# Interaction tower: fewer visits of the top layers, moved row turns, and a store that is not waited for

## What was changed

All 38 units of the top layers now come at every fourth step (steps 3, 7, 11, ...), three or four in one visit, where before most steps held one; in the last chunk its own first layer is dealt in the same way, four units at a time. The turns move to even steps that follow a burst or a visit. Row 4 is turned at step 2 for its use at step 10, row 7 at step 20 rather than 19, row 8 at 28 rather than 27, and row 3 of the next chunk at 54 rather than 53. In the last block the targets are taken in the order 1, 2, 3, 0, 4 to 9. In the stream of SyncE, `store_y` no longer waits for its transfer to land (that wait is now `free_y`, almost a chunk later), row 4 goes ahead of the wait for `z_last`, and the third and fourth loads of `qp` come behind rows 7 and 8.

```diff
--- before.py
+++ after.py
@@ -31,7 +31,9 @@
 WAYS = 4
 QT = 2
 
-GROUPS = [(n, m) for n in range(BLOCKS) for m in range(n + 1)]
+
+LAST_TARGETS = [1, 2, 3, 0, *range(HOT + 2, BLOCKS)]
+GROUPS = [(n, m) for n in range(BLOCKS) for m in (LAST_TARGETS if n + 1 == BLOCKS else range(n + 1))]
 NG = len(GROUPS)
 FIRST = [n * (n + 1) // 2 for n in range(BLOCKS)]
 
@@ -101,9 +103,9 @@
 assert SPLIT_BY[-1] + SPLIT_AFTER[-1] == PIECES
 
 
-TURN_STEP = {4: 3, 5: 7, 6: 12, 7: 19, 8: 27, 9: 36}
-FIRST_TURN_STEP = {3: 2, 4: 7, 5: 12, 6: 17, 7: 23, 8: 30, 9: 38}
-NEXT_TURN_STEP = {0: 40, 1: 49, 2: 51, 3: 53}
+TURN_STEP = {4: 2, 5: 6, 6: 12, 7: 20, 8: 28, 9: 36}
+FIRST_TURN_STEP = {3: 2, 4: 6, 5: 10, 6: 16, 7: 22, 8: 30, 9: 36}
+NEXT_TURN_STEP = {0: 38, 1: 48, 2: 50, 3: 54}
 
 
 def turns_at(step, first, last):
@@ -112,10 +114,10 @@
 
 
 
-LOOK_UP_STEP = {19: 0, 20: 1, 24: 2, 25: 3, 41: 4, 42: 5, 45: 6, 46: 7}
+LOOK_UP_STEP = {19: 0, 20: 1, 24: 2, 25: 3, 39: 4, 40: 5, 43: 6, 44: 7}
 BUILD_LEAD = 3
 BUILD_AFTER = {step - BUILD_LEAD: f for step, f in LOOK_UP_STEP.items()}
-MASK_AFTER = {21: 0, 26: 1, 43: 2, 46: 3}
+MASK_AFTER = {21: 0, 26: 1, 41: 2, 45: 3}
 OH_RING = 2
 
 
@@ -145,13 +147,11 @@
     return part
 
 
-MLP_PART = dealt(MLP_UNITS, [(step, 0 if step % 4 == 2 else 2 if step % 4 == 3 and step < 17 else 1) for step in range(3, 34)]
-                 + [(step, 1) for step in range(35, NG) if step % 4 in (0, 3)])
-LAST_PART = dealt(MLP_UNITS, [(step, 0 if step % 4 == 2 else 2) for step in range(3, 28)])
+MLP_PART = dealt(MLP_UNITS, zip(range(3, NG, 4), (4, 3, 4, 3, 4, 3, 4, 3, 4, 4, 0, 2)))
+LAST_PART = dealt(MLP_UNITS, zip(range(3, 28, 4), MLP_DEPTH))
 OWN_FROM = 28
 EARLY = [(n, k) for k in range(ZT - 1) for n in range(H1T)]
-EARLY_PART = dealt(EARLY, [(step, 0 if step % 4 == 2 or step == 49 else 2 if step in (29, 33, 37, 41, 53) else 1)
-                           for step in range(OWN_FROM, NG - 1)])
+EARLY_PART = dealt(EARLY, [(step, H1T) for step in range(OWN_FROM + 3, NG, 4)])
 assert all(keep_step(k) <= step for step in EARLY_PART for n, k in EARLY_PART[step])
 for part in MLP_PART, LAST_PART:
     assert all(n >= H1T for step in range(keep_step(Z_TWICE), NG) for n, k in part[step])
@@ -299,6 +299,8 @@
             def store_y(c):
                 sp.wait_ge(mlp_kept, (c + 1) * MLP_ITEMS)
                 sp.dma_start(t_out[c], y[:, :]).then_inc(y_out, FULL)
+
+            def free_y(c):
                 sp.wait_ge(y_out, (c + 1) * FULL)
                 sp.sem_inc(y_free, 1)
 
@@ -353,16 +355,19 @@
                     if not last:
                         load_qp(c + 1, 0)
                         load_qp(c + 1, 1)
+                    load_s(c, 4)
                     sp.wait_ge(z_last, c)
                     load_dense(c)
-                    for n in range(HOT + 2, 7):
-                        load_s(c, n)
-                    if not last:
-                        load_qp(c + 1, 2)
+                    if c > 1:
+                        free_y(c - 2)
+                    load_s(c, 5)
+                    load_s(c, 6)
                 load_s(c, 7)
+                if c > 0 and not last:
+                    load_qp(c + 1, 2)
+                load_s(c, 8)
                 if not last:
                     load_qp(c + 1, 3)
-                load_s(c, 8)
                 load_s(c, 9)
                 if c + 2 < CHUNKS:
                     load_ids(c + 2)
@@ -371,6 +376,7 @@
                         load_s(c + 1, n)
                 if c > 0:
                     store_y(c - 1)
+            free_y(CHUNKS - 2)
             store_y(CHUNKS - 1)
             sp.wait_ge(y_out, CHUNKS * FULL)
 
@@ -438,7 +444,7 @@
                 n, m = GROUPS[g]
                 if not first or g >= 2:
                     pe.wait_ge(mul_done, c * NG + g - 1)
-                if m == 0:
+                if g == FIRST[n]:
                     slot = S_SLOT[n]
                     pe.wait_ge(s_in[slot], (c * S_USES[slot] + S_RANK[n] + 1) * (P // EMB) * FULL)
                 if first:
```

## The computation

```python
e = jnp.stack([tbl_0[ids[:, 0]], ..., tbl_39[ids[:, 39]]], axis=1)   # (2048, 40, 32)
iidx, jidx = jnp.triu_indices(40, k=1)
z = jnp.einsum('bpd,pde,bpe->bp', e[:, iidx], M, e[:, jidx])         # (2048, 780)
h = jnp.concatenate([z, dense_ctx], axis=1)                          # (2048, 796)
h = jnp.maximum(h @ W_top1 + b_top1, 0.0)                            # 512
h = jnp.maximum(h @ W_top2 + b_top2, 0.0)                            # 256
y = h @ W_top3                                                       # 1
```

## Where the time went without the edit

| what | value |
|---|---|
| three runs | 817.74, 818.97, 820.16 us |
| the profiled execution, its own time / its span | 817.12 us / 814.9 us |
| granted TensorE clock, share of full speed | 0.969 |
| PE / DVE / ACT / POOL busy | 683.0 / 587.6 / 207.6 / 494.8 us |
| VectorE product, 440 of them (page, part 5) | 1171 ns each |
| indirect gathers on GpSimd, 512 of them (page, part 5) | 966 ns each |
| one chunk, 458.20 to 548.70 us | 90.5 us: PE 81.7, DVE 67.4, POOL 61.0 busy |

### Profiler output for the unedited kernel

The page is one execution under the profiler, slowest core; times in us unless marked ns, Lnnn a source line. Parts: engine busy times, 40 slices in busy tenths (PEclk is TensorE's granted clock), DMA queues, the critical chain, the costliest instruction groups (busy, mean ns, idle before and its releaser), DMA issues.

```text
span 814.9 us, 16564 instructions
## 1 busy us (share of the span) xinstructions
PE 683.0 (84%) x6160; PEld 469.8 (58%) x6160; DVE 587.6 (72%) x607; ACT 207.6 (25%) x460; POOL 494.8 (61%) x516
## 2 busy tenths in 40 slices
PE   2436656888999899988999899988999899999998
PEld 1324334556665576655666676656666566566665
DVE  3567875687788677776787677776778677776774
ACT  2224510312241132313241132314141132311101
POOL 6777633457774777377773777377764777475000
PEclk9997777999999999999999999999999999999999
DMA  7578663355333534354333533254434533353110
GB/s 209 167 224 253 206 197 85 88 139 150 95 104 105 156 80 110 82 160 121 105 106 97 162 76 107 77 169 110 118 93 123 148 88 111 86 160 92 40 39 1
DMA packets 87181, 98.58 MB, mean 121 GB/s; under 512 B 17464, under 2 KB 68416, under 8 KB 86976
## 3 DMA queue, kind: packets, MB, share of 16 engines
q1 hardware_dynamic: 70720, 89.09, 34.7%
q0 software_dynamic: 16384, 8.42, 7.4%
HBM read 76.40 MB, written 21.05 MB: 120 GB/s over the span
## 4 chain that ended last, share of the span: by engine, by line
PE 51%; DMA 20%; DVE 13%; issue 8%; SPq 7%; ACT 1%; DVEq 0%; ACTq 0%
PE t_ps L448 18%; PE z_ps L462 17%; DMA s_rows<-HL 11%; PE mlp_ps L482 8%; DVE prod L681 8%; SPq L296 6%; DMA S<-s_rows 4%; PE hot_ps L433 4%; DVE picked L671 2%; DMA stage<-in_m 2%; DVE W L651 2%; DMA out_y<-y 2%; SPq L281 1%; PE turn_ps L418 1%; PE mlp_ps L497 1%
## 5 line engine op out<-in xcount | busy, mean ns | idle before, releaser
L390 POOL DMA_INDIRECT E<-in_tbl,idx x512 | 494.6, 966 | 253.3 <-issue 153.8
L681 DVE TENSOR_TENSOR prod<-t_ps,X 128x1024 f32<-128x1024 f32 (+1 forms) x440 | 504.4, 1171 | 182.0 <-PE t_ps L448 108.8
L448 PE MATMUL t_ps<-S,W 128*128 128x256 f32 x1680 | 303.3, 310 | 100.6 <-DVE prod L681 37.4
L448 PEld LDWEIGHTS t_ps<-S,W 128*128 128x128 f32 x1680 | 233.3, 196 | 193.8 <-DVE prod L681 85.6
L462 PE MATMUL z_ps<-prod,picks 128*32 128x256 f32 x3360 | 223.5, 397 | 0.1
L462 PEld LDWEIGHTS z_ps<-prod,picks 128*32 128x32 f32 x3360 | 106.4, 112 | 88.2 <-issue 22.1
L482 PE MATMUL mlp_ps<-z,stage 128*128 128x256 f32 x392 | 112.7, 384 | 1.7 <-ACT h L590 1.1
L567 ACT ACTIVATE X<-turn_ps 128x256 f32<-128x256 f32 x80 | 30.7, 384 | 202.7 <-PE turn_ps L421 161.1
L482 PEld LDWEIGHTS mlp_ps<-z,stage 128*128 128x128 f32 x392 | 63.2, 191 | 5.8 <-ACT h L590 3.7
L433 PE MATMUL hot_ps<-oh,T 128*128 128x256 f32 x240 | 46.9, 321 | 21.6 <-DVE oh L665 15.7
L433 PEld LDWEIGHTS hot_ps<-oh,T 128*128 128x128 f32 x240 | 35.5, 198 | 32.5 <-issue 25.0
(11 more groups left out here) (36 smaller groups left out, 127.2 us busy)
## 6 DMA issues: line engine op xcount, KB each, us to landing
S<-s_rows SPq DMA_DIRECT2D x320, 128.0 KB
s_rows<-HL SPq DMA_DIRECT2D x80, 256.0 KB
stage<-in_m SPq DMA_DIRECT2D x26, 480.0 KB, 5.4
E<-in_tbl,idx POOLq DMA_INDIRECT x512
qp<-qp_rows SPq DMA_DIRECT2D x32, 256.0 KB, 3.4
stage<-in_w SPq DMA_DIRECT2D x1, 1792.0 KB, 8.4
z<-in_hot SPq DMA_DIRECT2D x1, 1024.0 KB, 5.0
dense<-in_dense SPq DMA_DIRECT2D x8, 128.0 KB, 4.0
```

Source lines behind the costliest of these rows:

```text
L390: pool.indirect_dma_start(out=E[:, e % E_RING, bt, s * EMB:(s + 1) * EMB], out_offset=None, in_=tables[f], in_offset=bass.IndirectOffsetOn ...
L448: last = pe.matmul(t_ps[:, (g + par) % 2, a, :], W[:, end - P:end], S[:, S_SLOT[n], a, :], start=True, stop=True)
L681: nc.vector.tensor_tensor(prod[:, g % PROD_RING, 0:size, :], t_ps[:, (g + par) % 2, 0:size, :], X[:, x_slot(m, par), :].unsqueeze(1).broad ...
```

## Forecast, written ahead of the run

It took a loop between TensorE and VectorE to set the pace: 5.5 us from it plus 3 from late rows, less 2 lost, is 6.5 us a chunk; over 7 chunks 45 us, giving 774 us, range 756 to 797.

## Timing with the edit

New time over old: 0.9595, so faster.

The kernel after takes 786.63 us (median of four runs, 784.23 to 788.03), the kernel before 819.57 us on the same chip: ratio 0.9595, interval 0.956 to 0.963, so 32.9 us less. Forecast were 774 us, with a range of 756 to 797.

The account below looks back on a forecast made before the run.

Parts of the forecast that it names:

- 38.5 us from the loop: In steady chunks TensorE and VectorE wait on each other in turn, which sets the pace; shortening this gives 5.5 us a chunk.
- The unit in the loop: A top-layer unit of 0.60 us between last transform and burst; moved where products run beside it, 0.4 us a cycle gained.
- one cycle, of 6.15 us: Four steps of a steady chunk, read as about 6.15 us and counted 13.75 times a chunk.
- Late rows: TensorE waited 8.0 us in two chunks, at rows 4 and 7, behind SyncE's transfers; 3 of 4 us a chunk return.
- The loss set against the gain: GpSimd's gathers, about 81 us of a chunk, and row 3's later turn may lose some 2 us a chunk.
- The other side: Four-unit visits starve VectorE once per cycle, 0.5 us each, and rows 7 and 8 stall TensorE: about 835 us, chance 0.03.

## Review

### Why the prediction was right, and where its sum was not

**The main cause.** The kernel became 32.9 us faster because several orders were changed together, and no one of them gives it. Each put back alone in the kernel after gives: the visits of the top layers 805.1 us, the steps of four look-ups and two masks 807.0, the order of SyncE's transfers 795.3, the steps of the turns 783.2, against 786.6 with all. So the visits carry 18.5 us, the look-ups 20.4, the transfers 8.6 and the turns nothing. Those runs were not made beside the kernel after; by the ratios to the kernel before, which ran beside each, the shares are 16.6, 17.3 and 5.4 us, and 6.1 us lost for the turns. The visits carry this only together with the rest: alone in the kernel before they gave 825.9 us, ratio 1.0023 (0.9981 to 1.0064). The traces show where the time was gained: over chunks 1 to 6, 16.8 us in steps 10 to 17, where TensorE had waited 14.8 us for row 4 and no longer waits; 16.1 us in steps 42 to 49, where a look-up had held the burst; and 5.5 us in the last chunk. The three stretches between give 2.6 us, and the boundaries take 11.5.

**What was luck.** The forecast of 774 us is 12.6 us below the measured time and the range holds it, but the terms don't match. The largest, 38.5 us from the loop, didn't come by the cause that it gave; 16 us of look-ups, which it left out, and gains of the visits in places that it didn't name stand where it was.

**The unit in the loop: right to look there, wrong that it would pay by itself.** The forecast took 0.4 us in each cycle of four steps as gained, 5.5 us a chunk, because a unit of 0.60 us stood between the last transform and the burst. It also named fewer turns between float32 and fp32r, which no run prices. With the visits alone, chunk 1, in which the clock never fell before or with them, took 87.8 us for 88.4: 0.6 us. The three stretches of steps 18 to 41 took 37.6 us, as before. They held 22 units in place of 16, so the visits made room for six units of 0.43 us by the chain of waits, an estimate of 2.6 us. That room becomes time only where the units were taken from, and there other waits stood: in the first stretch those for row 4, which grew from 14.8 to 21.5 us, and in steps 42 to 49 the look-up. That these two held back the gain is read from the traces; visits together with only one of the other orders were not tried. VectorE's idle time moved rather than fell: ahead of products and tails together it was 194.6 us for 187.3. The step of the forecast that failed is that it read one cycle, of 6.15 us, and multiplied it by 13.75, though the stretches had different limits; 13.75 such cycles make 84.6 us, and the chunk took 90.5.

The clock took a part too, which the forecast didn't have. With the visits alone ten stretches and boundaries of chunks 1 to 6 had half clock in them, for two before; the eight more, at 1.5 us each (15.7 us for 14.2 in steps 42 to 49), make an estimate of 12 us. But since chunk 1 gained only 0.6 us at full clock, the clock doesn't explain why 5.5 us a chunk stayed away.

Even in the full change the visits work elsewhere than forecast. Of the 19.0 us between the spans with and without them, 5.4 lie in the last chunk, whose own first layer they deal anew (5.0 us with the visits alone), 5.0 in the inner stretches of chunks 1 to 6, and 7.0 at two boundaries where the program jumps back and TensorE idled 4.51 and 3.85 us in place of 2.71 and 2.43. Why the visits shorten this wait stays open.

**The look-ups: not in the forecast at all.** TensorE fetches rows of small tables by a short look-up, and VectorE must mask one result before the next look-up may begin. Steps 42 to 49 took 14.2 us before and 11.6 after; six times 2.6 us is 16 us. With only the look-ups put back the stretch took 14.3 us at full clock and 15.9 where half the clock was granted in it, which was so in five of six chunks; before, in none. So the clock is an estimated 8 of the 20 us of that run, and 16 us is the better figure for the change. At full clock VectorE worked 10.9 us with the look-ups back and 10.6 in the kernel after, so it isn't load but waiting. A look-up ahead of the burst of step 45 waited 0.80 us (before) to 1.25 us (look-ups put back) for a mask queued behind a product, and the burst and the next products with it. All such waits fell from 6.0 us to 1.1. The diff showed these steps moved by two; the prediction doesn't name them. Whether the step of the look-ups or that of the masks does it was not tried apart, nor were the look-ups moved alone in the kernel before.

**Late rows: right mechanism, too large.** The forecast read 4 us of wait a chunk and took 3 us as returned, 21 us over seven chunks, by the order of SyncE's transfers. The waits did fall by that much, from 26.1 to 5.2 us. But that order alone took away 13.7 us of wait, and the time it carries is about 11.5 us in the kernel before (ratio 0.9866, 0.9795 to 0.9937) and 5 to 9 us in the kernel after. The rest of the waits went with the steps of the turns: with the old ones TensorE waits 14.1 us for rows, and steps 10 to 17 take 81.1 us for 72.2 over six chunks. The order of the transfers removed no time in steps 26 to 33, although its waits for row 7 went: 13.0 us with and without. A wait of one engine for one cause is not the time that its removal gives.

**The loss set against the gain: near in size, by another cause.** The forecast held back 2 us a chunk, 14 us, for GpSimd's gathers and the later turn of row 3. GpSimd still waited 70.0 us for turns, and no run shows that it set the pace. What was lost is the boundary, 11.5 us over six. Four turns stand there within twelve steps, each right behind a burst, and VectorE stood for ScalarE's two copies ahead of its product. With the old turn steps the six boundaries take 140.7 us, but the inner stretches lose 14.2 us. With the product ahead of the tails the kernel took 784.0 us: the wait moved to the transforms and to later rows. So neither gives the 11.5 us for nothing. About 5 of them are an estimate of what half clock costs there. That 14 us were held back and 11.5 lost is chance.

**The other side.** That visits of four units would starve VectorE was given 835 us; its sum, 0.5 us over 96 cycles less 21 us for the rows, gives 846. With the visits alone, 825.9 us is no change within its interval, and the stretch with eight units did grow from 11.6 to 13.1 us. In the whole change, where it takes 13.0, it is more than paid back. Row 7, turned a step later, caused no wait in chunks 1 to 7.

### What to carry to other kernels

Cut a loop body into stretches by an instruction that recurs in it, and ask of each stretch what limits it, before multiplying one cycle by the count. When work is moved from stretch B to stretch A, check that B can run faster without it; here a look-up that waited for VectorE, and rows that came late, stood in B. Compare stretches at the same granted clock, or the clock is taken for an effect of the edit. Small instructions that need an answer from another engine should be placed where nothing critical is behind them: four look-ups of half a us, with two masks, were worth some 16 us.

### What the runs showed of the hardware

TensorE's granted clock fell to half at the boundary of four of the six chunks after, and in one before. The timeline of TensorE in the kernel after, at the place where the loop jumps back:

```profile
341.71 0.59 PE L454 MATMUL t_ps<-S,W 128*128 128x256 f32 x3
345.01 1.60 PE L454 MATMUL t_ps<-S,W 128*128 128x256 f32 x7 [2.71 <-issue]
346.54 2.56 PE L468 MATMUL z_ps<-prod,picks 128*32 128x256 f32 x22
```

Seven transforms take 1.60 us, where they take 1.07 at 607.48 us of the same trace. The granted clock is 0.60 over them and 0.57 over the burst, so that most of both had the lower of the two levels, 1.2 GHz, after 2.71 us in which TensorE waited for nothing that the profile shows. This idle time comes where the program jumps back. The Trainium skill, "Runtime: NRT & Kernel Launch", section "Instruction fetch mechanics", says that a taken branch breaks the sequential prefetch of instructions; the trace agrees in place, and no run here took the loop away. It is 2.11 us in the kernel before, and up to 4.51 us with the visits put back.

At two other boundaries the burst came at half clock (3.57 and 3.27 us for 1.93) after a wait of 1.39 or 1.40 us for VectorE; at the five more of this kernel with the same wait, that behind chunk 0 among them, it did not. What a low stretch costs is seen in two boundaries of the kernel after without the jump:

```profile
596.40:620.10 23.70, 19.55 (x190) 13.77 (x190) 18.25 (x21) 3.42 (x10) 17.41 (x18) 1.00 0.61 174
422.90:448.30 25.40, 21.25 (x190) 14.30 (x190) 18.24 (x21) 3.44 (x11) 18.54 (x20) 0.93 0.56 163
```

1.7 us. The kernel before had one such boundary, at the jump: 25.6 us at clock 0.93, beside 24.1 at full clock. Four times 1.5 to 1.7 us less that one is an estimate of 5 us, out of the 11.5 lost at the boundaries. It was not tried apart. The rest is seen at full clock too: 23.8 us for 22.6 at a boundary without the jump, 25.0 for 24.1 at one with it.

The Trainium skill, "TensorE: Matmul & The Clock Gate", section "HAM oscillation — how this bites in real kernels", tells of gaps between bursts that bring the engine back to the lower clock each time; the trace agrees that the low stretches follow idle time, but not every such gap was followed by one.
